# Attention with interleaved expert products: two wide matmul groups are issued as four 32-column matmuls and moved ahead in their slot

### What does this kernel compute?

```python
xn = layernorm(x)                      # x: (4, 4096, 1024)
# attention on xn viewed as B=2, S=2048 blocks; 16 "heads" come from a plain reshape
Q = (xn @ Wq.T).reshape(H, b, s, 64)   # K, V alike
atten = softmax(einsum('hbqd,hbkd->hbqk', Q, K))
out = einsum('hbqk,hbkd->hbqd', atten, V).reshape(b, s, -1)
attn = normalise(out + xn)             # one mean and variance per batch entry
# mixture of 8 linear experts, top 2
for e in range(8):
    y += gates[:, e:e+1] * ((xn @ w_in[e].T) @ w_out[e].T)
result = x + attn + y
```

### Which lines change?

The expert products and the value projections are each issued as four matmuls with 32 weight columns, which write the four 32-partition strips of the same bank from the same moving data. In a slot, the expert products and the value projection now come directly behind the row sums, ahead of the other filler. VectorE empties the expert bank as the first thing of its slot. The table `MMS` is unchanged.

```diff
@@ pe_v
         for kt in range(8):
-            last = pe.matmul(self.BK["F1"][:, 0:512],
-                             xt[:, kt, th * 128:(th + 1) * 128],
-                             self.wslice(2, kt, dc * 512, 512),
-                             start=(kt == 0), stop=(kt == 7))
+            for r in range(0, 128, 32):
+                x0 = th * 128 + r
+                last = pe.matmul(self.BK["F1"][r:r + 32, 0:512],
+                                 xt[:, kt, x0:x0 + 32],
+                                 self.wslice(2, kt, dc * 512, 512),
+                                 start=(kt == 0), stop=(kt == 7))
@@ pe_mm
-        mm = pe.matmul(self.BK["F0"][:, 0:512], self.AR[:, a:a + 128],
-                       self.AR[:, w:w + 512], start=(kt == 0),
-                       stop=(kt == 31))
+        mm = None
+        for r in range(0, 128, 32):
+            mm = pe.matmul(self.BK["F0"][r:r + 32, 0:512],
+                           self.AR[:, a + r:a + r + 32],
+                           self.AR[:, w:w + 512], start=(kt == 0),
+                           stop=(kt == 31))
@@ pe_slot
     def pe_slot(self, pe, b, c):
+        for j in range(MMS[b * SLOTS + c], MMS[b * SLOTS + c + 1]):
+            self.pe_mm(pe, j)
+        if b + 1 < NB and c in S_V:
+            self.pe_v(pe, b + 1, S_V.index(c))
         if c % 8 == S_OTR and 8 * b + c // 8 >= 1:
             self.pe_otr(pe, 8 * b + c // 8 - 1)
...
-            if c in S_V:
-                self.pe_v(pe, b + 1, S_V.index(c))
-        for j in range(MMS[b * SLOTS + c], MMS[b * SLOTS + c + 1]):
-            self.pe_mm(pe, j)
@@ dve_slot
+        i = b * SLOTS + c
+        if MMS[i + 1] // 32 > MMS[i] // 32:
+            self.dve_mev(dv, MMS[i] // 32)
         if c % 8 == S_OTR and 8 * b + c // 8 >= 1:
             self.dve_norm(dv, 8 * b + c // 8 - 1)
...
-        i = b * SLOTS + c
-        if MMS[i + 1] // 32 > MMS[i] // 32:
-            self.dve_mev(dv, MMS[i] // 32)
```

### Where does the old version spend its time?

How to read it: one execution, slowest core, us unless ns; L and a number is a source line. 1 busy time by engine, 2 the same in 40 slices (tenths; PEclk the granted TensorE clock), 3 DMA queues, 4 the chain that set the end, 5 groups by cost and what they waited for, 6 DMA issues and landing times.

```text
span 3257.6 us, 69686 instructions; the slowest of 8 cores (3236.3 to 3257.6 us)
## 1 busy us (share of the span) xinstructions
PE 3197.0 (98%) x26498; PEld 1225.0 (38%) x26498; DVE 955.5 (29%) x2038; ACT 2010.2 (62%) x2100; POOL 179.5 (6%) x338
## 2 busy tenths in 40 slices
PE   6999999999999999999999999999999999999999
PEld 3334343433333333334343434343433333344444
DVE  3313131313132222222231313131313211355644
ACT  3667776777777777777777777777777777300000
POOL 1000100000000000000000000000000000000000
PEclk8899999999999999999999999999999999999999
DMA  9262737464554546372627273736354446422312
GB/s 171 57 113 63 125 77 117 85 106 96 89 109 79 107 77 119 60 124 57 117 53 132 54 125 64 123 67 111 79 96 81 83 87 146 109 65 65 93 43 104
DMA packets 112427, 303.90 MB, mean 93 GB/s; under 512 B 10736, under 2 KB 48624, under 8 KB 103920
## 3 DMA queue, kind: packets, MB, share of 16 engines
q0 software_dynamic: 53504, 207.69, 39.6%
q1 hardware_dynamic: 58608, 91.77, 9.0%
HBM read 465.67 MB, written 33.55 MB: 153 GB/s over the span
## 4 chain that ended last, share of the span: by engine, by line
PE 91%; issue 3%; ACT 2%; DVE 2%; DMA 1%; DVEq 0%; POOL 0%; ACTq 0%; POOLq 0%
PE P_F L573 27%; PE P_O L603 16%; PE P_S L587 16%; PE P_S L704 11%; PE P_F L528 8%; PE P_O L614 6%; PE P_F L539 4%; PE P_F L704 3%; ACT AR L430 2%; DMA AR<-wvT 1%; PE P_F L551 1%; PE P_F L499 1%; DVE yst L830 0%; DVE lst L718 0%; DVE lst L717 0%
## 5 line engine op out<-in xcount | busy, mean ns | idle before, releaser
L430 ACT ACTIVATE AR<-P_S 128x1024 bf16<-128x1024 f32 x2048 | 1981.4, 1022 | 794.2 <-PE P_S L589 791.1
L573 PE MATMUL P_F<-AR 128*128 128x512 bf16 x4096 | 1046.4, 381 | 1.3 <-DVE AR L839 0.5
L587 PE MATMUL P_S<-AR 64*128 64x512 bf16 x2048 | 636.9, 384 | 28.2 <-ACT AR L430 26.2
L589 PE MATMUL P_S<-AR 64*128 64x512 bf16 x2048 | 638.8, 385 | 0.0
L603 PE MATMUL P_O<-AR 128*32 128x512 bf16 x8192 | 635.5, 387 | 0.9 <-DVE AR L802 0.7
L573 PEld LDWEIGHTS P_F<-AR 128*128 128x128 bf16 x4096 | 346.8, 97 | 518.6 <-issue 241.9
L614 PE MATMUL P_O<-AR,onesb 128*32 128x512 bf16 x4096 | 401.8, 382 | 0.0
L704 PE MATMUL P_S<-AR 128*128 128x512 bf16 x1640 | 362.4, 379 | 1.1 <-DVE AR L839 1.1
L587 PEld LDWEIGHTS P_S<-AR 64*128 64x128 bf16 x2048 | 146.3, 93 | 479.7 <-issue 472.5
L246 POOL DMA_DIRECT2D AR<-win x256 | 138.0, 546 | 2598.4 <-PE P_F L573 2593.4
L801 DVE CAST AR<-P_O 128x512 bf16<-128x512 f32 x128 | 88.5, 692 | 653.2 <-PE P_O L614 653.2
(11 more groups left out here) (85 smaller groups left out, 1104.6 us busy)
## 6 DMA issues: line engine op xcount, KB each, us to landing
AR<-win POOLq DMA_DIRECT2D x256, 512.0 KB, 9.4
AR<-wout POOLq DMA_DIRECT2D x64, 1024.0 KB, 16.3
AR<-xb SPq DMA_DIRECT2D x48, 512.0 KB, 11.2
md<-AR SPq DMA_DIRECT2D x128, 128.0 KB, 7.8
AR<-md SPq DMA_DIRECT2D x8, 2048.0 KB, 13.8
out<-AR SPq DMA_DIRECT2D x16, 512.0 KB, 2.6
AR<-AR SPq DMA_DIRECT2D x30, 256.0 KB, 4.1
xtd<-AR SPq DMA_DIRECT2D x8, 512.0 KB, 7.6
```

What stands on the lines that cost most here:

```text
L430: ac.activation(AR[:, o:o + 1024], self.pS[n % 2][:, 0:1024], AF.Exp, bias=-EXPS).then_inc(S["exp"], 1)
L573: mm = pe.matmul(self.BK["F0"][:, 0:512], self.AR[:, a:a + 128], self.AR[:, w:w + 512], start=(kt == 0), stop=(kt == 31))
L587: pe.matmul(self.pS[n % 2][:, 0:512], AR[0:64, k0:k0 + 128], AR[0:64, q0:q0 + 512], start=True, stop=True)
L589: pe.matmul(self.pS[n % 2][:, 512:1024], AR[64:128, k0:k0 + 128], AR[64:128, q0:q0 + 512], start=True, stop=True).then_inc(S["st"], 1)
```

### How long did it take before?

| what | value |
| --- | --- |
| time, median of 3 runs | 3243.55 us (3242.97 to 3244.21) |
| the profiled execution | 3259.18 us, span of its slowest core 3257.6 us |
| spans of the 8 cores | 3236.3 to 3257.6 us |
| TensorE matmul busy | 3197.0 us, 98% of the span, 26498 matmuls |
| ScalarE busy | 2010.2 us, 62% |
| VectorE busy | 955.5 us, 29% |
| granted TensorE clock of the 8 cores, mean | 0.989 to 0.999 |
| chain that ended last, by engine | PE 91%, issue 3%, ACT 2%, DVE 2%, DMA 1% |
| expert products (L573) | x4096, 1046.4 us busy |
| value projections (L539) | x496, 121.1 us busy |
| instruction queue of the DMA | 228 packets, 3.74 MB |

### What happened to the run time?

The kernel now needs 0.74% less time.

| | before | after |
| --- | --- | --- |
| time, median | 3243.88 us | 3220.55 us |
| ratio, 95% interval | | 0.9926 (0.9911 to 0.9942) |
| median span of cores 0 to 3, and of 4 to 7, in the profiled run | 3239.8, 3248.6 us | 3213.1, 3210.0 us |
| TensorE matmuls | 26498 | 40231 |
| ScalarE exponentials, busy | 1981.4 us | 1979.7 us |

The change takes 23.3 us off by these medians and 0.74% by the ratio; the forecast was 40 us.

A forecast was written before the change was run, and what follows sets the result against it. The prediction took TensorE to set the pace in the sixteen attention blocks, with slack in ScalarE's exponentials except in a few slots. It summed -60 us saved and +20 us added to -40 us, giving 3204 us, range 3178 to 3262.

The forecast's parts named there:

- 0.10 us a slot: TensorE, slots without 128-column items: with expert products in 32-column form, one 0.10 us change of shape goes.
- About 600 x 0.10 = 60 us: TensorE in the attention blocks: one 0.10 us change of shape saved in about 600 slots, 60 us off the path.
- a few per block: Slots taken off the count of some 620 because the exponential, 1.02 us each, ends the wait there.
- At most 23 us: TensorE: 4096 products and 496 in value projections, each a set at 0.222 instead of 0.217 us, add at most 23 us.
- The other side, issue: TensorE's 13,776 more matmuls: if issue needs 75 ns a pair, expert slots last 2.7 us, kernel about 3370 us; slower 0.18.

### Why was the prediction right in direction and too large?

The main cause of the measured 23.3 us: expert products and value projections now have the shape of the row sums ahead of them, and up to 0.106 us of shape change goes from each slot in which no 128-column work follows. Slots with six products fell from 2.701 to 2.595 us. Over cores 0 to 5 the slots with products alone and the value slots gave 42.6 us together (25.2 + 8.9 + 2.2 + 6.3), and a longer wait for ScalarE in the fifth slot (slot 4) of blocks 1 to 15 took 16.5 us back.

- **The direction, and 0.10 us a slot.** Right: 2.701 - 2.595 = 0.106 us in slots with six products and 3.133 - 3.027 = 0.106 us in value slots. In the slots of Q and K the step only moved, as forecast: 603.2 us before, 603.3 us after. With the 32-column form but the old order, that step was not moved but added, and those slots took 25.9 us more; that kernel was 0.2% slower than before (ratio 1.0021).
- **"About 600 x 0.10 = 60 us".** The count was good, the size per slot was not: 594 slots with products alone or a value projection at 0.106 us each would be 63.0 us, and 42.6 came. The forecast took off "a few per block" where ScalarE's exponentials end the wait. In fact the median of the 71 slots with up to four products was 2.416 us before and 2.415 us after, and the 170 with five fell from 2.485 to 2.416 us, 0.069 of the 0.106. By these figures the floor kept some 12 us; the other 9 are of the size of the stalls told below. The floor is the way from scores to scores through ScalarE, in us: start of the scores to the exponential 0.55 (908.67 to 909.22 in the changed kernel), two exponentials 1.94, their end to the second scores 0.14 (908.78 to 908.92), less 0.22 between the two pairs of scores, 2.41 in all. It holds where ScalarE had idled before; a slot 5 behind a slot 4 that waited went down to 1.83 us. No run moved the floor, so it is read from rows and not shown by an experiment. ScalarE busy for 62% of the span hid it.
- **"At most 23 us" for slower sets.** The step failed in kind. Five sets of four start within 0.87 us, as five wide matmuls did; the 0.222 us read between value matmuls and row sums isn't the rate of a run of sets. What the form costs instead are scattered stalls. Per core, what slots exceed the others of their kind by adds up to 8.0 to 23.7 us after and 3.6 to 4.0 us before; it is 11.9 to 19.3 us with the form alone and 2.0 to 3.9 us with the order alone. They also spread the cores (3203.1 to 3221.0 us in the profiled run), and the slowest counts.
- **Missing: what the moved work feeds.** The forecast priced the new order on TensorE alone. In slot 1 the transposes of the outputs now follow five products, so VectorE starts 1.09 us later (2.38 instead of 1.29 us into the slot) on 6.4 us of unbroken work, at whose end ScalarE needs a reciprocal square root before it can go on with exponentials. The wait was there before, 0.33 us or so in a slot 4 of 2.82 us; slot 4 came to 4.10 us. That is 1.28 us more; the 0.19 us beyond 1.09 is about what slots 2 and 3, with five and six products, are shorter by (0.07 and 0.106 us). Shown twice: with the transposes of slot 1 put back ahead of the products, the kernel took 3205.5 us; with TensorE untouched and VectorE's LayerNorm statistics ahead of those of y, 3196.4 and 3198.6 us. The new order with wide products had the wait as well, 3.92 us a slot 4, 1.10 us more than before, and took 3254.9 us, 0.3% more than before.
- **The other side, issue.** It was named as a general rate of 75 ns a pair and 3370 us. That didn't come: 36 pairs of weight load and matmul fit in 2.42 us in slots with five products and 40 in 2.60 us with six. What came are the scattered stalls, and they follow packets of the instruction queue: TensorE's 50 waits over 0.25 us without a semaphore, on the eight cores in blocks 1 to 15, each ended 0.97 to 1.68 us after one had landed. That points to instructions that came late; no run isolated it.

The terms as they came: -60 became -42.6, +20 became scattered stalls, most of them already inside that sum, and +16.5 had no term. All slots together fell by 26.4 us in the mean of cores 0 to 5, and the slowest core, which the metric takes, by less. That the kernel without the added wait took 3205.5 us, next to the forecast of 3204, is in part luck: an oversized gain stood against a price of another kind.

VectorE's early emptying of the expert bank wasn't undone on its own, so what it is worth stays open; it is not what made the added wait in slot 4, since that went while it stayed in place.

### What carries over to other kernels?

Matmuls of one tile shape belong together: count the changes of shape in a loop before splitting a wide matmul into columns, and split and reorder in one step. When work moves ahead in an in-order engine, follow what it pushed back through the other engines to the next place where the pace-setting loop waits; a stage that comes once in 64 slots took 39% of this gain (16.5 of 42.6 us). And ask of each kind of slot how far it can shrink before the other engine's round trip is the limit; a mean of busy shares doesn't tell. Where one matmul becomes four, look for waits without a semaphore in the trace after.

### What did the runs show of the hardware?

- Four 32-column matmuls of 512 moving columns, each with its own weight load, kept the pace of one 128-column matmul, 0.217 us a set, in runs of 20 and 24 (0.87 us between the first and last start of 20).
- The same matmuls let TensorE run dry now and then: 1.70 us with nothing to wait for in the middle of a set of products. The instruction queue of the DMA carried 336 packets instead of 228. All 50 such waits over 0.25 us (eight cores, blocks 1 to 15) ended 0.97 to 1.68 us after one of these packets had landed; before the change there were 8, none over 0.34 us. Of 124 slots that exceeded the median of their kind by over 0.25 us, slot 4 left out, 104 hold a point 1.45 us behind a landing, where 31% of all slots do. That points to late instructions, but no run isolated it.
- A change of tile shape cost 0.08 to 0.11 us each way between 128-column, 64-row and 32-column matmuls; from the short transposes to wide products, both 128x128, there was none (0.02 us between starts). The order decided how often it was paid.
